# Deformable samples from 32x32 tiles of x and its row differences, instead of products of whole rows weighted afterwards

### Which function is being tuned?

```python
x = _L0_conv_ref(x, ...)       # attention on the last 32x32 patch, layers and an F test
def _L1_conv_ref(x, w1, g1, b1, w_off, w_def, w3, g3, b3):
    xd = relu(group_norm(conv1x1(x, w1), g1, b1))          # 32 channels, 128x128
    offset1 = conv3x3(xd, w_off)                           # 18: (dy, dx) of 9 taps
    out1 = deform_conv(xd, offset1, w_def)                 # bilinear samples, then 3x3 weights
    out = out1 + xd
    return relu(group_norm(conv1x1(out, w3), g3, b3)) + x
# in deform_conv, for each tap k and pixel:
#   py = y + ky + dy ; px = x + kx + dx
#   sampled = four corners of xd around (py, px), weighted bilinearly, 0 outside the image
#   out1 = einsum('bckhw,ock->bohw', sampled, w)
```

### What was edited?

The image is laid out as four quarters of 32 rows, one on each group of 32 partitions, and stays in SBUF (xd) with a halo of two. A window is 4 rows of each quarter (8 windows); it is cut into 5 strips of 28 pixels, the last of 16 (40 units). VectorE transposes 32x32 tiles of xd (xt, x' on partitions, channels in the free dimension), and GpSimd subtracts neighbouring rows. The offsets are split in three bfloat16 parts, go through a table in DRAM and come back as `rows`; a product with `sel` spreads px (or dy) over the partitions. ScalarE makes |px - x'| and then the hat with a Relu; VectorE makes two tilts, hat times max(dy, 0) and hat times min(dy, 0). A sample is x times hat, plus the difference below times the first tilt, plus the difference above times the second. It is the sum of three products with K=32 and M=32, four row groups (quarters) times four column groups (rows of x, modulo 4). ScalarE evicts the samples, and the 3x3 weights are a product with K=128 over four rows of x. The projection to the output channels is made for each window in phase 2, kept in SBUF (hh) and its statistics taken at once with bn_stats, so phase 4 has no projection. The ring of x loads in phase 1 has 4 slots instead of 3, and the xd activation is one of phase 1. Per unit:

```diff
-                            mm = nc.tensor.matmul(ps_u[:, i % 2, k // SPLITAT, n * K * IC:(n + 1) * K * IC], hats[:, g % 2, k, r, :],
-                                                  z[:, t % 2, k, i + ky:i + ky + K, :].rearrange("p r o -> p (r o)"), start=True, stop=True)
...
+                def fill(u, pair):
...
+                    w, t = strip_of(u)
+                    p = K * WIDTH[t]
+                    if pair == 0:
+                        pe.wait_ge(diff_made, w + 2)
+                        pe.wait_ge(tilt_made, 4 * (u + 1))
+                    at_least(pe, evicted, PAIRS * (u - 1) + pair + 1)
+                    taps = [hats[:, u % 2, n, 0:WROWS * K * p].rearrange("p (m x) -> p m x", x=p) for n in range(K)]
+                    for n in range(K):
+                        for r in (0, 1, 2, -1, 4, 3):
+                            lo, hi = max(r - 1, 0), min(r + 1, WROWS - 1)
+                            row = WROWS * w + SIDE + r - (n == 2)
+                            part = slice(0, IC) if n == 0 else slice(IC, 2 * IC)
+                            j = r % WROWS
+                            for g in (2 * pair, 2 * pair + 1):
+                                own = slice(IC * g, IC * g + IC)
+                                mm = nc.tensor.matmul(ps_s[IC * j:IC * j + IC, g, lo * p:(hi + 1) * p], xt[own, row // WROWS % SLOTS, row % WROWS, t, part],
+                                                      taps[n][own, 2 * lo + r + 1:2 * hi + r + 2:2, :], start=(n == 0 and -1 <= r < WROWS - 1), stop=(n == K - 1), skip_group_check=True)
+                    mm.then_inc(fill_made, 1)
...
+                def convolve(w):
+                    pe.wait_ge(evicted, PAIRS * STRIPS * (w + 1))
+                    pe.wait_ge(side_drained, side_number("conv", w) - 1)
...
+                                mm = nc.tensor.matmul(ps_side[IC * g:IC * g + IC, r * W:(r + 1) * W], wrot[:, r, kx, :], samples[:, g, K * r + kx, first:first + W],
+                                                      start=(kx == 0), stop=(kx == K - 1))
...
+                for u in range(UNITS):
+                    w, i = divmod(u, STRIPS)
...
+                    for pair in range(PAIRS):
+                        fill(u, pair)
+                        if u + 2 < UNITS:
+                            positions(u + 2, 0, pair)
+                    if u + 2 < UNITS:
+                        for half in range(2):
+                            positions(u + 2, 1, half)
+                    if w and i == 0:
+                        convolve(w - 1)
+                    elif w and i in (1, 2):
+                        project(w - 1, i - 1)
+                    elif i == 3 and w + 2 <= LAST:
+                        offsets(w + 2)
```

On ScalarE and VectorE:

```diff
+                def distance(u, half):
...
+                    nc.scalar.activation(dist[:, half, 0:n], ps_px[:, 0:n], ACT.Abs, bias=neg[:, 0:1]).then_inc(dist_made, 1)
...
+                def hat(u, half):
...
+                    nc.scalar.activation(hats[:, u % 2, 0, half * n:(half + 1) * n], dist[:, half, 0:n], ACT.Relu, bias=one[:, 0:1], scale=-1.0).then_inc(hat_made, 1)
...
+                def evict(u, pair):
...
+                    nc.scalar.activation(samples[:, 2 * pair:2 * pair + 2, :, first:first + p],
+                                         ps_s[:, 2 * pair:2 * pair + 2, 0:WROWS * K * p].rearrange("p g (m x) -> p g m x", x=p), ACT.Copy).then_inc(evicted, 1)
...
+                def tilts(u):
+                    n = TAPS * 2 * WIDTH[strip_of(u)[1]]
...
+                        for m, towards in ((1, ALU.max), (2, ALU.min)):
+                            nc.vector.scalar_tensor_tensor(hats[:, u % 2, m, own], ps_py[:, half, 0:n], 0.0, hats[:, u % 2, 0, own], towards, ALU.mult).then_inc(tilt_made, 1)
```

### What did one profiled run look like?

How to read it: one execution, slowest core, us unless ns; L and a number is a source line. 1 busy time by engine, 2 the same in 40 slices (tenths; PEclk the granted TensorE clock), 3 DMA queues, 4 the chain that set the end, 5 groups by cost and what they waited for, 6 DMA issues and landing times. The chain is left out here.

```text
span 779.7 us, 13488 instructions; the slowest of 8 cores (746.4 to 779.7 us)
## 1 busy us (share of the span) xinstructions
PE 680.0 (87%) x5157; PEld 498.1 (64%) x5157; DVE 550.3 (71%) x920; ACT 349.3 (45%) x791; POOL 255.7 (33%) x188
## 2 busy tenths in 40 slices
PE   1796986479999999999999999999999999949745
PEld 0342542247778768877877878777877887737723
DVE  0364574661633747899799798889889889937924
ACT  1231232163533345566567456556566556513214
POOL 5000120001221344455555344455355434332100
PEclk9988898695555558999999988999999999956959
DMA  8969898026406000200228031041031000000027
GB/s 254 317 212 292 236 326 216 0 54 140 76 2 104 1 0 1 52 1 15 39 47 183 14 66 28 1 79 21 14 71 22 1 1 3 0 1 0 2 57 223
DMA packets 45300, 61.79 MB, mean 79 GB/s; under 512 B 5107, under 2 KB 34995, under 8 KB 44720
## 3 DMA queue, kind: packets, MB, share of 16 engines
q1 hardware_dynamic: 44576, 59.98, 30.4%
q10 hardware_dynamic: 432, 0.37, 0.2%
q0 software_dynamic: 224, 0.54, 0.2%
HBM read 53.27 MB, written 6.46 MB: 77 GB/s over the span
## 5 line engine op out<-in xcount | busy, mean ns | idle before, releaser
L1160 PE MATMUL ps_u<-z,hats 128*128 128x96 f32 x2304 | 387.6, 307 | 0.8 <-DVE prod L1252 0.8
L1160 PEld LDWEIGHTS ps_u<-z,hats 128*128 128x128 f32 x2304 | 334.5, 214 | 74.2 <-issue 74.2
L949 POOL TENSOR_SCALAR hats<-dist 128x512 f32<-128x512 f32 x93 | 183.5, 1973 | 269.9 <-ACT dist L1025 180.6
L1025 ACT ACTIVATE dist<-ps_px 128x512 f32<-128x512 f32 x288 | 170.1, 596 | 116.0 <-PE ps_px L1113 112.1
L1217 DVE TENSOR_REDUCE conv<-prod 128x32 f32<-128x864 f32 x128 | 208.2, 1628 | 0.0
L1252 DVE TENSOR_TENSOR prod<-ps_u,hy 128x480 f32<-128x480 f32 (+1 forms) x256 | 142.8, 598 | 25.8 <-PE ps_u L1160 24.8
L1209 DVE TENSOR_SCALAR hats<-dist 128x512 f32<-128x512 f32 x195 | 91.3, 492 | 85.0 <-ACT dist L1025 84.9
L1113 PE MATMUL ps_px<-pxrows,sel 29*128 29x512 bf16 x288 | 121.1, 420 | 13.7 <-issue 10.8
L990 ACT ACTIVATE z<-ps_z 128x288 f32<-128x288 f32 x126 | 51.6, 410 | 59.4 <-PE ps_z L1073 59.3
L1113 PEld LDWEIGHTS ps_px<-pxrows,sel 29*128 29x128 bf16 x288 | 26.4, 92 | 47.1 <-issue 23.4
L1073 PE MATMUL ps_z<-wzq,xq 128*128 128x288 f32 x126 | 54.2, 430 | 0.2 <-ACT z L990 0.2
(11 more groups left out here) (249 smaller groups left out, 542.5 us busy)
## 6 DMA issues: line engine op xcount, KB each, us to landing
xr<-in_x SPq DMA_DIRECT2D x16, 1920.0 KB, 12.8
shifted<-xd_padded SPq DMA_DIRECT2D x21, 320.0 KB, 5.3
xs<-xd_padded SPq DMA_DIRECT2D x64, 64.0 KB, 2.1
out<-y SPq DMA_DIRECT2D x16, 256.0 KB, 4.0
xres<-xd_padded SPq DMA_DIRECT2D x12, 256.0 KB, 8.1
xres<-in_xown SPq DMA_DIRECT2D x2, 1536.0 KB, 13.7
xd_padded<-xres SPq DMA_DIRECT2D x4, 520.0 KB, 7.3
others<-in_patches SPq DMA_DIRECT2D x1, 1536.0 KB, 14.3
```

The source lines that it names most:

```text
L949: in_turn(nc.gpsimd.tensor_scalar(hats[:, group % 2, k, :, :].rearrange("p r w -> p (r w)"), dist[:, (TAPS * group + k) % DISTS, :], 1.0, ...
L1025: nc.scalar.activation(dist[:, q % DISTS, :], ps_px[:, q % 2, :], ACT.Abs).then_inc(px_drained, 1)
L1160: mm = nc.tensor.matmul(ps_u[:, i % 2, k // SPLITAT, n * K * IC:(n + 1) * K * IC], hats[:, g % 2, k, r, :], z[:, t % 2, k, i + ky:i + ky + ...
```

### How long did it take before?

| what | value |
|---|---|
| median time of 3 runs | 788.44 us (784.58 to 791.26) |
| profiled execution: span, slowest core | 779.7 us |
| TensorE busy | 680.0 us (87%), 5157 matmuls |
| VectorE / ScalarE / GpSimd busy | 550.3 / 349.3 / 255.7 us |
| first and last product of L1160 start at | 178.4 and 737.0 us |
| phase 4, first instruction to end of span | 751.3 to 779.7 us |
| projection of phase 4 in the chain that ended last (L1519) | 16.18 us |

### Did it help?

The edit saved 39.1% of the run time.

The kernel after takes 478.31 us (477.52 to 479.63) against 789.85 us for the kernel before on the same chip: ratio 0.609, 95% interval 0.604 to 0.615. The profiled execution has a span of 476.8 us; before it was 779.7 us. In some executions of a kernel the cores of one die show a lower granted clock and the time is some per cent longer, so the ratios here compare executions without that.

What follows compares the result with a forecast made beforehand. It took TensorE to bound the rewritten stretch: 185 us to the first sample, 200 of TensorE work, 45 for half clock, 8 of drain and 27 for statistics and store made 465 us, range 425 to 560.

Steps and rivals of the forecast that it cites:

- TensorE bounds the stretch, before and after: Rewritten deformable stretch: TensorE is the bound, busy 97% of the time from 300 us on, and needs some 200 us afterwards.
- Eight tiles in flight, 97 us of streaming: Sampling products: 2,880 small products stream 442,000 columns, 774 us serially, but with eight in flight 97 us.
- 1.75 ns a column, from the old sampling products (L1160): Column price for the new sampling products, taken from the old weighted products: 168 ns for 96 columns.
- 78 us of issue beneath it, a small product every 27 ns: Issue of the 2,880 sampling products at the attention's 27 ns each: 78 us, hidden beneath the streaming.
- 45 us for positions and 57 for offsets, weights and projection: Other TensorE work of the stretch: 160 position products about 45 us; offsets, 3x3 weights and projection 57 us.
- 45 us for the low clock: Rewritten stretch: half clock speed expected again for part of it, adding 45 us.
- Start at 185 us, 8 us of drain, 27 us at the end: Around the stretch: first sample near 185 us, 8 us drain after it, 27 us for statistics and store.
- The way to be slower: no overlap, 774 us of serial products, 1,100 us: Sampling products in different row groups don't overlap and wait for weights: 774 us, kernel about 1,100 us; slower given 0.04.
- Four in flight, 560 us: Sampling products: with four in flight instead of eight, the kernel takes 560 us.
- ScalarE and VectorE pass beside it: Rewritten stretch: ScalarE needs about 150 us and VectorE about the same, both hidden beside TensorE.

### Why was the prediction right, and where its terms were off?

**The main cause.** The deformable stretch was bound by TensorE before and is so after, and the sampling products, the largest part of it, fell from 387.6 to 144.1 us of busy time. They did so because they now run as 32x32 products on eight tiles of the array side by side. That was shown on the chip by reordering them: the same products, ordered so that one tile's run stands behind another's, held TensorE for 748.8 us and the kernel took 1123.46 us, slower than the 789.85 us before; with one row group at a time (four tiles) it took 575.74 us; with eight it takes 478.31 us. Part of these differences is the clock, which fell in both reorderings; without that, the one-tile order comes to an estimated 800 us (478 and 325 more, from 6.08 against 1.63 us at full clock for the 36 products of a wide pair: one strip of 28 pixels, two quarters of the image). So without the overlap the change would have gained nothing, although the other TensorE work between the first and the last sampling product fell too, from 257.9 to 116.0 us: the z products (54.2 us) are gone, and the position products take 62.1 in place of 121.1 us. That is the second part of the gain. The relief of VectorE is not the cause: with 24 of its 27 terms a pixel left out, the old kernel was only 2.2% faster (1.3 to 3.1%), at 767.45 us. The clock is not either: it was 0.86 over the stretch in both kernels.

The Trainium skill ("TensorE: Matmul & The Clock Gate", Measured speedup vs the span model) reports 3.07 times for four row tiles and 10.6 times for 16 tiles, with 512 columns each. The runs here agree in kind: four tiles (here four column groups of one row group) make a wide pair 2.6 times and eight tiles 3.7 times as fast as the one-tile order (6.08, 2.33 and 1.63 us), with products of 48 to 252 columns and a reference order that still has 3.3 records in flight.

**The forecast of 465 us (425 to 560) held: 478.31 us.** Step by step:

- *TensorE bounds the stretch, before and after.* Right. It was busy 98.6% of the window from 340 to 400 us before and 99% from 240 to 400 us now; over the whole stretch it is 96% in both.
- *Eight tiles in flight, 97 us of streaming.* The mechanism was right, the term too small: 144.1 us were measured. At full clock a pair costs its columns over eight tiles at about 1.5 ns and a fixed 0.4 us, which the prediction didn't have; over 80 pairs that is 32 us. At full clock the 64 wide pairs (1.63 us) and 16 narrow ones (strips of 16 pixels, 1.13 us) would come to an estimated 122 us; the rest is mostly the time at half clock, where a wide pair takes 2.90 us.
- *1.75 ns a column, from the old sampling products (L1160).* The number was near the truth by luck. It divided busy time by records and took a record for a product; a product has two. So the old product of 96 columns took 336 ns, 3.5 ns a column, and at half clock that was the price of its weights: halving the columns of the old products took a record only from 267 to 247 ns, of which 232 ns were the weight load. The columns of the new products cost 1.5 ns at full clock and 3.3 at half.
- *78 us of issue beneath it, a small product every 27 ns.* This took the 27 ns of a record for that of a product, the same slip, and 5,760 records at that rate would be 155 us. That isn't a limit either: a narrow pair's 72 records take 1.13 us, 16 ns a record.
- *45 us for positions and 57 for offsets, weights and projection.* Too small: 62.1 us (33.7 and 28.4) and 72.6 us (29.3, 26.0 and 17.3), part of it at half clock. The row that the first term rests on gives 0.42 us for a position product, which for 160 of them is 67 us and not 45.
- *45 us for the low clock.* That term stood apart from the others and covered much of what they lacked. 97, 45, 57 and 45 are 244 us; the stretch from the first to the last sampling product took 250.3. The sum is right, its parts are not. The clock was at 0.5 from the first sample, 187.8 us, to about 240 us, and again from 405.5 us, after TensorE had been idle for 5.49 us, to about 420 us. A mean of 0.86 over the stretch means some 70 us at half speed, which cost at most 35 us (an estimate), not 45.
- *Start at 185 us, 8 us of drain, 27 us at the end.* Start 187.8 us. From the last sample to phase 4 it took 14 us and not 8: the last window's 3x3 weights, projection and statistics follow one another to 447.1 us, and the first instruction of phase 4 starts at 452.5. Phase 4 took 24.4 us.
- *The way to be slower: no overlap, 774 us of serial products, 1,100 us.* The run in the one-tile order gave 748.8 and 1123.46 us, but only in part for that reason: a wide pair took 6.08 us at full clock, where serial columns at 1.75 ns would take 10.6, and the clock, at 0.54 to 0.57 from 300 us on, took the rest. *Four in flight, 560 us* measured 575.74.
- *ScalarE and VectorE pass beside it.* Right: in the 250.4 us of the stretch ScalarE was busy for 146.2 us and VectorE for 130.5, where 150 each were forecast; the tilts alone took 90.7 us. Even when the products streamed half of their columns, which took a wide pair from 1.63 to 1.07 us and the kernel to 462.42 us, TensorE waited only 3.1 of 160 us for the distances and the tilts.

Keeping the projected channels in SBUF seems to have moved work more than saved it, though no run took it out: phase 4 takes 24.4 us in place of 28.4, and the projection, 16.2 us of the old closing chain, is 17.3 us of TensorE, nearly all of it inside the stretch that TensorE bounds.

### What carries over to other kernels?

Price a small matmul by its two parts, columns streamed and weights loaded, and check from the trace how many records a product has before dividing a busy time by a count. If the useful part of a big operand is a 32-wide band, cut it into 32x32 tiles and order the products so that row groups and column groups alternate: the same 36 products cost 1.63, 2.33 or 6.08 us at full clock by their order alone. Check the granted clock of each variant before reading its time as an instruction price, as a variant with less work can run at a lower clock.

### What did the runs show of the hardware that was not expected?

A busy TensorE is not enough for its full clock. In the old kernel with VectorE's sums shortened and each main product streaming 48 columns instead of 96, the granted clock stayed at 0.50 (1.2 GHz) in every window from 180 us to 1030 us, TensorE was busy 100% of the time from 300 to 900 us, and the kernel took 1.332 times as long with less to compute; with 96 columns the clock was at 1.00 from 300 to 400 us and at 0.89 to 1.00 after, and with the short sums alone it was at 0.97 from 300 to 700 us. The new kernel ran at 0.54 to 0.57 with one tile at a time (300 to 1080 us) and at 0.60 to 0.83 with four (200 to 450 us), TensorE busy 100% of the time in both, and at 0.96 to 1.00 from 240 to 400 us with eight tiles interleaved. What decides it, these runs don't show.

A weight load in fp32 is longer at the lower clock: 128 columns kept the load busy for 132 ns a record at 0.96 (178.53 us for 1,356) and 232 ns at 0.50 (378.02 us for 1,629). The Trainium skill ("TensorE: Matmul & The Clock Gate", LDWEIGHTS (loading the stationary operand)) has the time go by the number of columns, P / 1.2 ns, from which 107 ns for 128 is an estimate. The durations measured here are longer, by a quarter at 0.96 and to more than twice that at half clock, and they decide.

What the fixed 0.4 us of a pair of 36 small products is stays open. The Trainium skill ("TensorEngine Tiling (Array Packing)", Key Properties) says that a change of tiling mode drains the array, and position products of 128x128 stand between the pairs here. They stand there in the four-tile order too, where only 0.2 us a pair are left over (2.33 and 1.43 us for 1,512 and 864 columns in each column group), which suggests that a drain is at most part of the 0.4 us. No run took the position products out.
